# Attention in a Perceiver kernel: blocks of four scores and four maxima, two mixes, one accumulator bank

## The edit

The order of the work in `attend` becomes four blocks a head: four scores alternated with four maxima, then two mixes. The accumulator is one bank (7); the freed bank makes a fourth for the maxima. Of every four maxima two lie in adjacent banks and are reduced by one instruction over 1024 columns. Scores, shift, totals and turned totals share the three-bank ring, in the order that `ring_order` lists; `ring_read` counts their readings by ScalarE. The turned totals are copied to SBUF before they are divided. The loops over heads on ScalarE and VectorE are otherwise as before. The diff, cut to its core:

```diff
+LUMPS = SCORES // 4
+MAX_OPS = NMAX // 4 * 3
 AHEAD = 10
+LEAD = 3
 RING = 3
+MAX_RING = 4
-        def score_bank(g0, n):
-            return bank((SCORES * g0 + n) % RING)
-        def head_bank(g0):
-            return 6 + g0 % 2
-        def max_bank(g0, k):
-            return bank(RING + (NMAX * g0 + k) % RING)
+        SHIFT_AT, TOTALS_AT, TURNED_AT = SCORES, SCORES + 1, SCORES + 2
+        def ring_order():
+            order = [(0, SHIFT_AT)]
+            for head in range(H):
+                for n in range(SCORES):
+                    order.append((head, n))
+                    if n == LEAD + 11 and head < H - 1:
+                        order.append((head + 1, SHIFT_AT))
+                    if n == LEAD + 7 and head and head % HQ == 0:
+                        order.append((head // HQ - 1, TOTALS_AT))
+                    if n == LEAD - 1 and head > HQ and head % HQ == 1:
+                        order.append((head // HQ - 1, TURNED_AT))
+            return {what: place for place, what in enumerate(order)}
+        PLACES = ring_order()
+        def place(layer, n, what):
+            return len(PLACES) * layer + PLACES[n, what]
+        def ring_bank(p):
+            return bank((p + 2) % RING)
+        mix_bank = 7
+        def max_bank(k):
+            return bank((5, 6, 4, 3)[k % MAX_RING])
+        def wide_max_bank():
+            return psum[:, 5:7, :].rearrange("p b n -> p (b n)")
+        def max_ops(k):
+            return 3 * (k // MAX_RING) + max(k % MAX_RING, 1)
...
-            def head(layer, it, u):
-                first = isinstance(it, int) and it == 0 and u == 0
-                g0 = H * layer + 4 * it + u
+            def head(layer, head):
+                g0 = H * layer + head
                 for n in range(SCORES):
                     act.wait_ge(scored, SCORES * g0 + n + 1)
                     g = n // 2
-                    if n % 2 == 0 and not (isinstance(g0, int) and GROUPS * g0 + g < NBUF):
+                    if n % 2 == 0 and GROUPS * g0 + g >= NBUF:
                         act.wait_ge(mixed, GROUPS * g0 + g - NBUF + 1)
-                    nc.scalar.activation(pbuf[:, g % NBUF, n % 2 * BANK:(n % 2 + 1) * BANK], score_bank(g0, n),
-                                         ACT.Exp, scale=SCALE).then_inc(probs, 1)
-                    if n == 4 and not first:
+                    nc.scalar.activation(pbuf[:, g % NBUF, n % 2 * BANK:(n % 2 + 1) * BANK],
+                                         ring_bank(place(layer, head, n)), ACT.Exp, scale=SCALE).then_inc(ring_read, 1)
+                    if n == LEAD - 1 and head > HQ and head % HQ == 1:
+                        copy_turned(layer, head // HQ - 1)
+                    if n == LEAD + 3 and head:
                         finish(g0 - 1)
-                    if n == 7 and u == 0 and not first:
-                        copy_totals(g0 // HQ - 1)
-                    if n == 11 and not (isinstance(it, int) and NBUF * it + u == H - 1):
-                        stack_shift(g0 + 1, 4 * it + u + 1)
+                    if n == LEAD + 7 and head and head % HQ == 0:
+                        copy_totals(layer, head // HQ - 1)
+                    if n == LEAD + 11 and head < H - 1:
+                        stack_shift(layer, head + 1)
...
+            def wide_head_max(g0, u, k):
+                slot = max_ops(k) - 1
+                dve.wait_ge(max_ps, NMAX * g0 + k + 2)
+                nc.vector.tensor_reduce(mx[:, u % 2, slot:slot + 1], wide_max_bank(), AX.X, ALU.max).then_inc(max_part, 1)
+            def head_maxima(g0, u, ks):
+                for k in ks:
+                    if k % MAX_RING == 0:
+                        wide_head_max(g0, u, k)
+                    elif k % MAX_RING >= 2:
+                        head_max(g0, u, k)
...
-                    if NMAX * g0 + k >= RING:
-                        pe.wait_ge(max_part, NMAX * g0 + k - RING + 1)
+                    if NMAX * g0 + k >= MAX_RING:
+                        pe.wait_ge(max_part, max_ops(NMAX * g0 + k - MAX_RING))
...
+            def ring_free(p):
+                if p >= RING:
+                    pe.wait_ge(ring_read, p - RING + 1)
...
             def score(layer, head, n, between=None):
                 if n == 0:
-                    pe.wait_ge(shift_sb[0], g0 + 1)
-                    pe.wait_ge(shift_sb[1], g0 + 1)
-                if SCORES * g0 + n >= RING:
-                    pe.wait_ge(probs, SCORES * g0 + n - RING + 1)
+                    pe.wait_ge(ring_read, place(layer, head, SHIFT_AT) + 1)
+                elif n == 1:
+                    pe.wait_ge(shift_up, g0 + 1)
+                ring_free(p)
...
             def mix(layer, head, g):
-                pe.wait_ge(probs, SCORES * g0 + 2 * (g + 1))
+                pe.wait_ge(ring_read, place(layer, head, 2 * g + 1) + 1)
                 if g == 0:
                     pe.wait_ge(v_staged, g0 + 1)
-                    if g0 % HQ == 1 and g0 > HQ:
-                        pe.wait_ge(head_done, g0 // HQ)
+                    if g0:
+                        pe.wait_ge(o_sb, g0)
...
             def attend(layer, head):
                 left = H - 1 - head
-                for g in range(GROUPS):
-                    for i in range(2):
-                        d, k = divmod(AHEAD + 2 * g + i, NMAX)
-                        d += 1
-                        e, n = divmod(RING + 2 * g + i, SCORES)
+                settle = head % HQ == 0 and head >= 1
+                for l in range(LUMPS):
+                    for i in range(4):
+                        d, k = divmod(AHEAD + 4 * l + i, NMAX)
+                        e, n = divmod(LEAD + 4 * l + i, SCORES)
                         if left >= e:
-                            score(layer, head + e, n, (head + d, k) if left >= d else None)
-                    if head == 0 and g == 0:
-                        for _ in range(3):
-                            mm(psum[:, head_bank(H * layer + 1), T:2 * T], to_stack[:, 0, 0, :], to_stack[:, 0, 0:2, :])
-                    if g >= 1:
-                        mix(layer, head, g - 1)
+                            score(layer, head + e, n, (head + 1 + d, k) if left >= 1 + d else None)
+                    if l >= 1:
+                        mix(layer, head, 2 * l - 2)
+                        mix(layer, head, 2 * l - 1)
                     elif head >= 1:
+                        mix(layer, head - 1, GROUPS - 2)
                         mix(layer, head - 1, GROUPS - 1)
-                    if g == 4 and left >= 1:
+                    else:
+                        for _ in range(8):
+                            mm(psum[:, mix_bank, T:2 * T], to_stack[:, 0, 0, :], to_stack[:, 0, 0:2, :])
+                    if l == 1 and settle:
+                        totals(layer, head // HQ - 1)
+                    if l == 2 and left >= 1:
                         shift(layer, head + 1)
-                    if head % HQ == 0 and head >= 1:
-                        b = (H * layer + head) // HQ - 1
-                        if g == 2:
-                            totals(b)
-                        if g == 6:
-                            pe.wait_ge(shift_sb[0], H * layer + head + 2)
-                            turn_totals(b)
+                    if l == 3 and settle:
+                        turn_totals(layer, head // HQ - 1)
```

More of the change, by code:

```diff
@@ L126, in perceiver @@
         qsp = sb("qsp", [P, PARTS, DC, T], F32R)
-        mx = sb("mx", [P, 2, NMAX])
+        mx = sb("mx", [P, 2, MAX_OPS])
         mrow = sb("mrow", [P, 2, TT])
@@ L286, in perceiver @@
         shift_ps = sem("shift_ps")
-        shift_sb = [sem(f"shift_sb{side}") for side in range(2)]
+        shift_up = sem("shift_up")
         scored = sem("scored")
-        probs = sem("probs")
+        ring_read = sem("ring_read")
         mixed = sem("mixed")
@@ L574, in copy_shift @@
                 pool.wait_ge(v_staged, H * layer + head + 1)
-                pool.wait_ge(shift_sb[0], H * layer + head + 1)
-                nc.gpsimd.tensor_copy(qst[r:r + 2, head, :], qst[SHIFT:LOW, head, :]).then_inc(shift_sb[1], 1)
+                pool.wait_ge(ring_read, place(layer, head, SHIFT_AT) + 1)
+                nc.gpsimd.tensor_copy(qst[r:r + 2, head, :], qst[SHIFT:LOW, head, :]).then_inc(shift_up, 1)
             def attention(layer):
@@ L582, in attention @@
                         if layer + it + u:
-                            pool.wait_ge(shift_sb[1], H * layer + NBUF * it + u)
+                            pool.wait_ge(shift_up, H * layer + NBUF * it + u)
                         stage_values(layer, it, u)
@@ L592, in _ @@
             pool.wait_ge(v_staged, LAYERS * H)
-            pool.wait_ge(shift_sb[1], LAYERS * H)
+            pool.wait_ge(shift_up, LAYERS * H)
             pool.wait_ge(in_e[0], 16 * PIECES)
@@ L669, in head, with stack_shift @@
                     g = n // 2
-                    if n % 2 == 0 and not (isinstance(g0, int) and GROUPS * g0 + g < NBUF):
```

(173 more changed lines are left out.)

3 lines of the change are left out of this document (2 added, 1 removed).

## What the kernel has to compute

```python
x = x + _L0_xattn_ref(_layernorm(x), ctx, ctx, Wq, Wk, Wv, Wo, bo)   # stage 1
x = x + _L0_attn_ref(...)      # stage 2
x = x + _L0_ffn_ref(...)       # stage 3
x = x + _L1_xattn_ref(_layernorm(x), ctx, ctx, Wq, bq, Wk, bk, Wv, bv, Wo, bo)   # stage 4
x = x + _L1_attn_ref(...)      # stage 5
x = x + _L1_ffn_ref(...)       # stage 6

# inside both cross-attentions; q 256 rows, k and v 4096 rows, 16 heads of 16
scores = jnp.einsum('bhqd,bhkd->bhqk', qh, kh) / np.sqrt(D_K)
weights = jax.nn.softmax(scores, axis=-1)
context = jnp.einsum('bhqk,bhkd->bhqd', weights, vh)
```

## Where the time went without the edit

| what | value |
|---|---|
| time, median of 3 runs | 676.85 us (673.5 to 677.77) |
| the profiled execution's own time | 676.7 us |
| its span | 675.0 us |
| mean granted TensorE clock | 0.977 |
| busy PE, DVE, ACT, POOL | 648.5, 510.0, 411.5, 49.7 us |
| chain that ended last, by engine | PE 89%, DVE 7%, ACT 2% |

### One profiled run, no edit

One profiled execution on the slowest core, in us unless ns is written; L12 is line 12 of the kernel. 1 busy time (PEld: TensorE's weight loads), 2 busy tenths in 40 slices (PEclk: granted clock), 3 DMA queues, 4 the chain that ended last, 5 costly groups with the idle time before them and its releaser, 6 DMA issues.

```text
span 675.0 us, 15381 instructions
## 1 busy us (share of the span) xinstructions
PE 648.5 (96%) x6072; PEld 443.9 (66%) x6072; DVE 510.0 (76%) x1001; ACT 411.5 (61%) x781; POOL 49.7 (7%) x96
## 2 busy tenths in 40 slices
PE   7999998999999999997999999999999998989997
PEld 6888887655555555545767655555555465789997
DVE  5565654879999999935458799999999245867884
ACT  3423234168988888891412688888888922456662
POOL 3000000001100010000000000010000600000000
PEclk9999999969999999999899799999999999989999
DMA  6475679703414335687000134234240020115520
GB/s 225 178 259 199 227 195 293 132 17 79 96 49 95 82 63 103 143 237 138 1 0 1 30 68 95 70 75 94 49 96 1 2 93 2 30 64 187 185 95 17
DMA packets 40025, 68.58 MB, mean 102 GB/s; under 512 B 12176, under 2 KB 23064, under 8 KB 36888
## 3 DMA queue, kind: packets, MB, share of 16 engines
q1 hardware_dynamic: 39960, 67.68, 37.0%
HBM read 50.50 MB, written 17.04 MB: 100 GB/s over the span
## 4 chain that ended last, share of the span: by engine, by line
PE 89%; DVE 7%; ACT 2%; issue 1%; POOL 0%; DVEq 0%; POOLq 0%
PE psum L1288 86%; PE psum L1316 1%; DVE stats L857 1%; DVE mx L982 1%; DVE expert_lo L1211 1%; DVE x L1063 1%; PE psum L1490 0%; ACT qst L704 0%; PE psum L1351 0%; ACT pbuf L673 0%; DVE arena L1144 0%; DVE w_rows L1217 0%; DVE y L886 0%; DVE pbuf L1104 0%; ACT hT L617 0%
## 5 line engine op out<-in xcount | busy, mean ns | idle before, releaser
L982 DVE TENSOR_REDUCE mx<-psum 128x1 f32<-128x512 f32 x512 | 320.7, 684 | 22.6 <-PE psum L1288 20.5
L673 ACT ACTIVATE pbuf<-psum 128x512 f32<-128x512 f32 x512 | 274.0, 604 | 39.2 <-PE psum L1288 25.9
L1288 PEld LDWEIGHTS psum<-qst,kst 50*128 50x128 f32 x1024 | 138.8, 189 | 104.8 <-ACT pbuf L673 89.1
L1288 PE MATMUL psum<-kst,qst 50*128 50x256 f32 x1024 | 206.6, 315 | 0.2 <-ACT qst L704 0.2
L1288 PE MATMUL psum<-qst,kst 50*128 50x256 f32 x1024 | 197.0, 313 | 1.1 <-ACT pbuf L673 0.7
L1288 PE MATMUL psum<-pbuf,vst 128*17 128x256 f32 x2048 | 162.1, 390 | 0.0
L1288 PEld LDWEIGHTS psum<-kst,qst 50*128 50x128 f32 x1024 | 144.3, 189 | 1.2 <-ACT qst L704 0.4
L1288 PEld LDWEIGHTS psum<-pbuf,vst 128*17 128x17 f32 x2048 | 34.5, 95 | 35.4 <-issue 1.3
L1288 PE MATMUL psum<-to_stack 64*128 64x256 f32 (+2 forms) x227 | 51.0, 360 | 0.8 <-ACT qst L704 0.2
L1288 PEld LDWEIGHTS psum<-to_stack 64*128 64x128 f32 (+1 forms) x227 | 35.2, 197 | 10.7 <-DVE mx L982 3.9
L652 ACT ACTIVATE arena<-psum,zero_col 128x512 fp32r<-128x512 f32 x16 | 11.0, 690 | 43.4 <-PE psum L1288 43.4
(11 more groups left out here) (215 smaller groups left out, 844.8 us busy)
## 6 DMA issues: line engine op xcount, KB each, us to landing
k_parts<-arena SPq DMA_DIRECT2D x16, 1024.0 KB, 4.9
kst<-k_parts SPq DMA_DIRECT2D x64, 256.0 KB, 4.6
kst<-k_parts SPq DMA_DIRECT2D x64, 128.0 KB, 4.7
pbuf<-in_ctx SPq DMA_DIRECT2D x8, 512.0 KB, 4.4
expert_raw<-in_L_ffn_gate_w SPq DMA_DIRECT2D x4, 512.0 KB, 4.3
expert_raw<-in_L_ffn_up_w SPq DMA_DIRECT2D x4, 512.0 KB, 5.2
expert_raw<-in_L_ffn_down_w SPq DMA_DIRECT2D x4, 512.0 KB, 6.0
pbuf<-in_L_ffn_gate_w SPq DMA_DIRECT2D x4, 512.0 KB, 4.0
```

The costliest lines, as they stand in the source:

```text
L673: nc.scalar.activation(pbuf[:, g % NBUF, n % 2 * BANK:(n % 2 + 1) * BANK], score_bank(g0, n), ACT.Exp, scale=SCALE).then_inc(probs, 1)
L982: nc.vector.tensor_reduce(mx[:, u % 2, k:k + 1], max_bank(g0, k), AX.X, ALU.max).then_inc(max_part, 1)
L1288: return nc.tensor.matmul(o, lhsT, rhs, start=start, stop=stop, **k)
```

## Timing with the edit

New time over old: 1.201, so slower.

The changed kernel takes 812.32 us (median of 4 runs, 811.14 to 813.66) against 676.81 us: a ratio of 1.201, 95% interval 1.197 to 1.205. The profiled execution has a span of 811.9 us at a mean granted clock of 0.924 (the granted clock is TensorE's, as a share of its full speed: 1.00 is 2.4 GHz, 0.50 is 1.2 GHz).

The account below looks back on a forecast made before the run. Three engines almost level at 10.33 us a head were taken as the bound; a closed TensorE-ScalarE chain makes it 13.8, 3.5 more on about 31 heads, 108 us on 676.85. Predicted 785 us, range 745 to 812.

Parts of the forecast that it names:

- What bounded the kernel before: In the 32 attention heads: three engines almost level, a head lasting 10.33 us, read from VectorE's maxima.
- The chain: Per attention block: exponential, fourth score with its maximum, mix, next exponential wait in turn through four buffers; 3.3 us.
- the savings fall off the path: In the heads: half of TensorE's score-mix switches and one VectorE reduction start in four saved, without shortening the time.
- The 13.8 us a head: Attention head after the change: four blocks, 13.1 us, plus ScalarE's copies of mix (0.38) and shift (0.36).
- the sum: The predicted head of the changed kernel: four blocks and two ScalarE copies, 13.8 us.
- The way to the other side: In the heads: chain overlaps more, VectorE sets the pace at 10.0 us, 667 us; faster by over 1%: chance 0.05.

## Looking back

### Why the prediction had the cause and missed the size

The main cause of the slower kernel, 812.3 us against 676.8, is a closed chain between TensorE and ScalarE. The change issues four scores and then two mixes, with three score banks and four buffers of exponentials. The fourth score must wait until ScalarE has read the bank of the block's first; the mix is issued behind that score; and ScalarE's next exponential must wait for that mix to have read the buffer. ScalarE stopped 1.24 us before every four exponentials. Eight buffers in one of the two layers brought that layer's heads from 14.16 to 10.65 us, and the other layer, on four, kept 14.16. Running the same mixes two groups earlier brought the whole to 685.2 us, and two scores and one mix in turn, with the rest of the change kept, to 681.7 us.

**What bounded the kernel before: right in the level, not in the engine.** The prediction held that TensorE, VectorE and ScalarE ran nearly level at 10.33 us a head, which it took from VectorE. The copies of the accumulator show 10.19 us for a plain head, that is one without totals, and over all a mean of 145.29/14 = 10.38 us. TensorE was the busiest, 145.12 us of the 145.29, with VectorE at 135.30 and ScalarE at 127.97.

**The chain, and that the savings fall off the path: right.** It was put at 3.3 us a block: four exponentials 2.04, last score and maximum 0.4, mix 0.63, handovers 0.2. The trace of the changed kernel has 3.31: four exponentials 2.07 from start to end, 0.05 to the score, 0.43 to the mixes and 0.76 to the next exponential. VectorE's saving was put at 0.33 us a head without a row to show it; four reductions over 1024 columns at 1223 ns, each in place of two at 688, are 4 x 0.153 = 0.61 us. With the block order undone and the rest of the change kept there was no gain either: a head took 10.50 us, since the next head's first score waited for the shift's copy.

**The 13.8 us a head: mis-sized, and this is the step that failed.** The prediction took every head as four blocks and two copies at an unchanged clock, 13.8 us. From the first to the fifteenth copy of the accumulator the two layers took 205.01 + 206.02 = 411.03 us for 28 heads, 14.68 a head. The 0.86 us that the sum lacks are three terms.

- **The clock, 0.38 us a head.** It was put at nothing, without a reason. Heads at full clock took 14.16 us, or 14.79 with totals; the 28 heads are 411.03 - 2 x (11 x 14.16 + 3 x 14.79) = 10.8 us longer. Nearly all of this stands in heads at a granted clock of 0.60 to 0.89; one head, 14.52 us at 1.00, has 0.36 us of it, and the reason for that is open. With three matmuls of no use added to three of four blocks the clock stayed up, and 20 of the 22 heads without totals took 14.05 to 14.16 us.
- **A plain head, 0.34 us.** The four blocks last 3.58 us (with the accumulator's copy), 3.31, 3.97 (with the shift's) and 3.30: 14.16. The copies were priced by their durations, 0.38 and 0.36; they cost 0.27 and 0.66, which is 0.19 more in all, and the rest is four blocks of 3.31 where the sum has 3.27. Exponentials start 0.49 us apart while each lasts 0.60, that is, they overlap; across the shift's copy two of them start 224.22 - 223.21 = 1.01 us apart, so this copy takes 0.52. The other 0.15 is GpSimd's copy of the shift, which the third score of the next block waits for: the idle time ahead of the following exponentials is 1.39, not 1.24.
- **The totals, 0.14 us.** The sum for the changed kernel has no totals, though the 10.33 us for the kernel before include them. A head with totals and their transposition took 14.79 us at a clock of 1.00, 0.63 more than its neighbours; that is six heads of the 28.

**From the heads to the whole.** The predicted rise was 3.5 us on 31 heads, 108 us; the two profiled spans differ by 811.9 - 675.0 = 136.9. The 28 heads rose by 411.03 - 290.60 = 120.4 us, 4.30 a head: the 0.86 us above, less 0.05 because the heads before took 10.38 and not 10.33. The rest of the program adds 16.5 us where three heads at 3.5 were reckoned: the last head of a layer alone went from about 7.1 us at a granted clock of 1.00 to 11.65 at 0.52. How much of these 16.5 us the clock has, no run shows.

**The way to the other side: did not happen.** The prediction gave 667 us to the case that the chain overlaps more than read. At full clock the wait of 1.24 us, or 1.39 behind a shift, comes back before each block's four exponentials.

**The clock.** The granted clock was 1.00 over the fourteen heads of either layer before, and 0.93 and 0.91 after, where TensorE waited in every block. In a block at 0.50, the lower of its two levels (1.2 and 2.4 GHz), the exponentials still took 2.08 us and the wait grew from 1.24 to 1.96: 4.05 us in place of 3.31. The Trainium skill (TensorE: Matmul & The Clock Gate, Terms) prices such stretches at the throttled time times the share of the clock that is missing; by that the estimate is 0.07 x 205 + 0.09 x 206 = 33 us. The heads' lengths give 10.8 us, and the measurement decides. The added matmuls raised the clock to 0.99, and the kernel still took 814.8 us: they lengthened the heads with totals from 14.79 to 15.57 us and the last head of a layer from about 11.65 to 13.32 and 14.31.

### What to carry to other kernels

Before an order is changed for fewer switches, follow each reused buffer once round: from the writer that waits, to the reader that frees it, to whatever stands ahead of that reader in its engine's order, and back. What counts is how many of its own instructions the waiting engine moves on in one round; here five exponentials became one, and every block then paid the latency of both engines. The same block order ran at 685 us once the mixes stood two groups earlier. An added instruction in such a chain is priced by how far it moves the next start, not by its duration.

### What the runs showed of the hardware

- One mix takes 0.63 us, and two in a row take 1.06: the second adds 0.43. The 0.20 us less is an estimate of what one switch between scores and mixes fewer can save; no run separates the switch from the overlap of two mixes.
- One reduction over 1024 columns in two banks takes 1223 ns, two over 512 take 2 x 688: 153 ns less. No run became faster by it; in the changed kernel these reductions are 1% of the chain that ended last.
- TensorE's granted clock was 0.98 to 1.00 in fourteen heads without totals of the changed kernel and 0.80 to 0.88 in five others with the same order of instructions. At 0.50 a block of four exponentials took 4.05 us in place of 3.31, and 0.72 of the 0.74 more stood in ScalarE's wait for TensorE.
